# Last pass of a two-layer graph network: the bias of x1 from Pool to VectorE, the shift to the tick's end, ScalarE's norms ahead of its gelus

**Profiler page.** How to read it: one execution, slowest core, us unless ns; L and a number is a source line. 1 busy time by engine, 2 the same in 40 slices (tenths; PEclk the granted TensorE clock), 3 DMA queues, 4 the chain that set the end, 5 groups by cost and what they waited for, 6 DMA issues and landing times. The chain is left out here.

```text
span 2076.4 us, 30521 instructions
## 1 busy us (share of the span) xinstructions
PE 1561.9 (75%) x9094; PEld 1236.5 (60%) x9094; DVE 1131.7 (55%) x4673; ACT 1004.0 (48%) x2550; POOL 1374.6 (66%) x1288
## 2 busy tenths in 40 slices
PE   0567777777748777887674799998899857878785
PEld 0356665666636666675553477777777736656564
DVE  0455556555613222233221688787777528787886
ACT  0355656565622222232220588887787524454454
POOL 0617777777767777777776567777777745555553
PEclk9778878888868888898886799999998978888887
DMA  7996877854429999996662688888777467777773
GB/s 196 243 249 181 219 209 210 217 154 140 113 67 289 280 283 285 309 304 198 209 190 60 207 272 256 272 273 267 257 261 256 152 227 257 250 262 240 256 263 108
DMA packets 371978, 464.19 MB, mean 224 GB/s; under 512 B 258292, under 2 KB 284148, under 8 KB 371752
## 3 DMA queue, kind: packets, MB, share of 16 engines
q1 hardware_dynamic: 327912, 385.10, 61.6%
q0 software_dynamic: 43904, 77.15, 13.2%
HBM read 260.42 MB, written 205.01 MB: 224 GB/s over the span
## 5 line engine op out<-in xcount | busy, mean ns | idle before, releaser
L451 PE MATMUL psum<-ones,ident 128*128 128x512 f32 x468 | 235.2, 646 | 132.6 <-PEq L412 49.4
L477 POOL DMA_INDIRECT work<-in_x,src_i x196 | 195.2, 996 | 111.4 <-issue 111.1
L482 POOL DMA_INDIRECT first<-work,half_i x196 | 196.4, 1002 | 103.5 <-issue 58.5
L477 POOL DMA_INDIRECT work<-second,src_i x196 | 193.0, 985 | 86.2 <-issue 57.6
L721 ACT ACTIVATE work<-work,shift,rstd 128x96 f32<-128x96 f32 (+1 forms) x392 | 150.2, 454 | 195.5 <-DVE shift L690 195.5
L477 POOL DMA_INDIRECT work<-first,src_i x196 | 196.6, 1003 | 70.7 <-issue 58.5
L482 POOL DMA_INDIRECT third<-work,row_i x196 | 197.8, 1009 | 59.9 <-issue 56.5
L482 POOL DMA_INDIRECT second<-work,half_i x196 | 197.6, 1008 | 59.7 <-issue 58.8
L451 PEld LDWEIGHTS psum<-ones,ident 128*128 128x128 f32 x468 | 92.5, 210 | 225.3 <-issue 169.6
L1509 POOL TENSOR_TENSOR rstd<-var_eps,minus_half 128x8 f32<-128x8 f32 x49 | 108.7, 2218 | 176.2 <-DVE var_eps L1552 176.2
L470 DVE SCALAR_TENSOR_TENSOR aggs<-follows,aggs,psum 97x128 f32<-97x128 uint8 x585 | 199.0, 340 | 1.2
(11 more groups left out here) (125 smaller groups left out, 3875.0 us busy)
## 6 DMA issues: line engine op xcount, KB each, us to landing
work<-in_x SPq DMA_DIRECT2D x96, 384.0 KB
work<-first SPq DMA_DIRECT2D x48, 768.0 KB
work<-second SPq DMA_DIRECT2D x48, 768.0 KB
both<-work SPq DMA_DIRECT2D x48, 768.0 KB
same<-both SPq DMA_DIRECT2D x48, 768.0 KB
first<-fill SPq DMA_DIRECT2D x25, 750.0 KB, 10.4
second<-fill SPq DMA_DIRECT2D x25, 750.0 KB
third<-zeros SPq DMA_DIRECT2D x25, 750.0 KB
```

Source lines behind the costliest of these rows:

```text
L451: nc.tensor.matmul(by_tile(bank(7, 512)), ident[:, :], ones[:, :].rearrange("p (a i) -> p a i", a=1).broadcast_to([P, Q, P]), start=True, ...
L477: pool.indirect_dma_start(to[:, k, :], None, table, at).then_inc(done, 16)
L482: pool.indirect_dma_start(table, at, of[:, k, :], None).then_inc(done, 16)
```

**Starting point.**

| | before |
|---|---|
| median of three runs | 2079.59 us |
| profiled execution: its own time, and its span | 2078.01 us, 2076.4 us |
| busy, whole kernel: PE, VectorE (DVE), ScalarE (ACT), Pool | 75%, 55%, 48%, 66% |
| last pass, 1900 to 2000 us: PE, DVE, ACT, Pool busy | 80.31, 80.31, 48.63, 52.33 us |
| the same stretch: granted TensorE clock, DMA share, moved | 0.81, 0.75, 254 GB/s |
| DMA by fortieths of the span: highest; in the last pass | 309; 227 to 263 GB/s |

**Computes.**

```python
h = jnp.maximum(_layernorm(x, axis=-1), 0.0)
x = x + _L0_gnn_ref(h, ...)          # x1, after the first layer
h = jnp.maximum(_layernorm(x, axis=-1), 0.0)
x = x + _L1_gnn_ref(h, ...)
# the end of _L1_gnn_ref, where its x is h:
combined = jnp.concatenate([x, aggregated], axis=-1)
update = _gelu(combined @ uW1 + ub1) @ uW2 + ub2
h = x + update
mu = jnp.mean(h, axis=-1, keepdims=True)
var = jnp.mean(jnp.square(h - mu), axis=-1, keepdims=True)
return (h - mu) * jax.lax.rsqrt(var + 1e-05) * ln_g + ln_b
```

**Patch.**

`bias` goes from Pool's program to VectorE's, where it runs behind the add, for the tile two back instead of the newest. VectorE's shift is made at the end of the tick in which the statistics were taken, in place of the beginning of the next one. `hid_rows` and `agg_rows` get four buffers in place of three, and `biased_rows` five in place of seven. ScalarE does the norms of a tick ahead of its gelus.

```diff
@@ -1431,17 +1431,17 @@
             of_masks = same[:, :, :].rearrange("p e i -> p (e i)")
             taken[0] = 0
             in_rows = piece(of_masks, 4, 2 * T * D)
-            hid_rows = piece(of_masks, 3, T * D)
-            agg_rows = piece(of_masks, 3, T * D)
-            biased_rows = piece(of_masks, 7, T * D)
+            hid_rows = piece(of_masks, 4, T * D)
+            agg_rows = piece(of_masks, 4, T * D)
+            biased_rows = piece(of_masks, 5, T * D)
             result_rows = piece(of_masks, 4, T * D)
             taken[0] = 0
             cols = piece(work, 4, H * P)
             OUTS = 5
 
             loaded = [sem(f"u_loaded{s}") for s in range(4)]
-            hid_in = [sem(f"u_hid{s}") for s in range(3)]
-            agg_in = [sem(f"u_agg{s}") for s in range(3)]
+            hid_in = [sem(f"u_hid{s}") for s in range(4)]
+            agg_in = [sem(f"u_agg{s}") for s in range(4)]
             stored = [sem(f"u_stored{s}") for s in range(4)]
             ones_set = sem("u_ones")
             added = sem("u_added")
@@ -1463,15 +1463,15 @@
                 @block.sync
                 def _(sp):
                     def load(n):
-                        s, s3 = n % 4, n % 3
-                        if n >= 3:
-                            sp.wait_ge(turned, 2 * (n - 2))
+                        s = n % 4
+                        if n >= 4:
+                            sp.wait_ge(turned, 2 * (n - 3))
                         for a, b in pieces(n):
-                            sp.dma_start(by_tile(hid_rows[a:b, s3, :], T), rows_of(before, n, a, b))\
-                                .then_inc(hid_in[s3], 16)
+                            sp.dma_start(by_tile(hid_rows[a:b, s, :], T), rows_of(before, n, a, b))\
+                                .then_inc(hid_in[s], 16)
                         for a, b in pieces(n):
-                            sp.dma_start(by_tile(agg_rows[a:b, s3, :], T), rows_of(third, n, a, b))\
-                                .then_inc(agg_in[s3], 16)
+                            sp.dma_start(by_tile(agg_rows[a:b, s, :], T), rows_of(third, n, a, b))\
+                                .then_inc(agg_in[s], 16)
                         if n >= 4:
                             sp.wait_ge(biased, n - 3)
                             sp.wait_ge(product, 2 * (n - 3))
@@ -1492,15 +1492,6 @@
 
                 @block.gpsimd
                 def _(pool):
-                    def bias(n):
-                        p, s = lines(n), n % 4
-                        pool.wait_ge(loaded[s], arrivals(n, 4))
-                        if n >= 7:
-                            pool.wait_ge(result, n - 6)
-                        v = in_rows[0:p, s, :].rearrange("p (t d) -> p t d", t=T)
-                        pool.tensor_tensor(by_tile(biased_rows[0:p, n % 7, :], T), v[:, :, 0:D],
-                                           per_column(lnb[0:p, :], p, T), ALU.add).then_inc(biased, 1)
-
                     def root2(n):
                         s = n % 2
                         pool.wait_ge(var2_done, n + 1)
@@ -1509,18 +1500,28 @@
                         pool.tensor_tensor(rstd2[:, s, :], var_eps2[:, s, :], minus_half[:, :], ALU.pow)\
                             .then_inc(rstd2_done, 1)
 
-                    ticks(STEPS, (0, bias), (3, root2))
+                    ticks(STEPS, (3, root2))
 
                 @block.vector
                 def _(dve):
                     nc.vector.memset(cols[D:W, :, :], 1.0).then_inc(ones_set, 1)
 
                     def add(n):
-                        p, s = lines(n), n % 3
-                        dve.wait_ge(hid_in[s], arrivals(n, 3))
-                        dve.wait_ge(agg_in[s], arrivals(n, 3))
+                        p, s = lines(n), n % 4
+                        dve.wait_ge(hid_in[s], arrivals(n, 4))
+                        dve.wait_ge(agg_in[s], arrivals(n, 4))
                         nc.vector.tensor_tensor(hid_rows[0:p, s, :], hid_rows[0:p, s, :], agg_rows[0:p, s, :],
                                                 ALU.add).then_inc(added, 1)
+
+                    def bias(n):
+
+                        p, s = lines(n), n % 4
+                        dve.wait_ge(loaded[s], arrivals(n, 4))
+                        if n >= 5:
+                            dve.wait_ge(result, n - 4)
+                        v = in_rows[0:p, s, :].rearrange("p (t d) -> p t d", t=T)
+                        nc.vector.tensor_tensor(by_tile(biased_rows[0:p, n % 5, :], T), v[:, :, 0:D],
+                                                per_column(lnb[0:p, :], p, T), ALU.add).then_inc(biased, 1)
 
                     def stats2(n):
                         p, s = lines(n), n % 2
@@ -1573,11 +1574,9 @@
                         dve.wait_ge(scaled, n + 1)
                         dve.wait_ge(biased, n + 1)
                         nc.vector.tensor_tensor(result_rows[0:p, s, :], result_rows[0:p, s, :],
-                                                biased_rows[0:p, n % 7, :], ALU.add).then_inc(result, 1)
-
-                    def step(new, old, shifted, last):
-                        if shifted is not None:
-                            shift2_by(shifted)
+                                                biased_rows[0:p, n % 5, :], ALU.add).then_inc(result, 1)
+
+                    def step(new, loading, old, last):
                         if last is not None:
                             scale(last)
                         if old is not None:
@@ -1590,8 +1589,12 @@
                             moments2(2, old)
                         if new is not None:
                             add(new)
-
-                    at_lags(STEPS, (0, 3, 4, 5), step)
+                        if loading is not None:
+                            bias(loading)
+                        if old is not None:
+                            shift2_by(old)
+
+                    at_lags(STEPS, (0, 2, 3, 5), step)
 
                 @block.scalar
                 def _(act):
@@ -1618,12 +1621,12 @@
                                                             scale=rstd2[0:p, s, t:t + 1])
                             last.then_inc(normed2_done, 1)
 
-                    ticks(STEPS, (1, gelu), (4, normalize2))
+                    ticks(STEPS, (4, normalize2), (1, gelu))
 
                 @block.tensor
                 def _(pe):
                     def turn(n):
-                        p, s = lines(n), n % 3
+                        p, s = lines(n), n % 4
                         pe.wait_ge(added, n + 1)
                         for h in range(2):
                             v = 2 * n + h
```

**Predicted.** VectorE was taken to set the last pass's pace. Removing the blocked shift saves 70 us, biases cost 43 us: 27 us, taken as 30 us with first biases in idle time, giving 2048 us, 8 in 10 between 2016 and 2062.

**After the run.** Change in run time: -3.3%.

The changed kernel takes 2011.43 us (median of four runs, 2009.63 to 2012.86), the kernel before in the same comparison 2078.25 us: a ratio of 0.9667, with a 95% interval of 0.9652 to 0.9682.

What follows compares the result with a forecast made beforehand.

Steps and rivals of the forecast that it cites:

- the main removal: In the last pass, VectorE's shift no longer waits behind Pool's bias: 49 x (1.606 - 0.17) = 70 us less.
- One step of the sum: In VectorE's last-pass tick, add, bias and 1.51 us of power stand in a row, so biases cost 43 us.
- a limit: Transfers in the last pass, at most 309 GB/s, would hold the gain to some 60 us if power ran beside bias.
- the case named beside it: In the last pass Pool's power runs beside VectorE's bias: tick near 6.2 us, gain 70 us or more before transfer limits.
- what the blocked shift cost: VectorE's shift, held by Pool's bias in the last pass: 49 x (1.606 - 0.17) = 70 us.
- what a bias on VectorE takes: A last-pass bias on VectorE costs like the scale, 0.95 us, or 0.87 us from start to start.
- the bias isn't hidden behind the power: In VectorE's last-pass tick, add, bias and 1.51 us of Pool's power follow in a row; tick about 7.07 us.
- The term of 43 us for the biases: The cost of putting the last pass's biases on VectorE: 49 x 0.87 = 43 us.
- ScalarE's order and the later release of buffers: In the last pass, ScalarE's order costs nothing; later release of input rows was named only in the strongest opposing case.
- the feared wait of 0.9 us in each tick: Strongest opposing case: PE, busy 80%, and later input-row release make VectorE wait about 0.9 us per tick; kernel 2090 us.

**Why the prediction was wrong.**

The forecast was 2048 us with a range from 2016 to 2062 us; the kernel takes 2011.43 us. The direction and the main removal were right. One step of the sum was wrong, and so was a limit set on the case named beside it.

**The main cause.** In the kernel before, Pool starts its bias (x1 + ln_b) at the moment when its power (the variance to -1/2) ends, which is when VectorE's shift may start as well. The shift, 0.17 us of work, stood behind the whole bias for 1.77 us in nearly every tick, on the engine that sets the pace. With the bias on VectorE the shift takes 0.17 us, and the bias itself costs next to nothing (42.9 us of work in the pass against 41.1 us less waiting), since it fills time in which VectorE would wait for Pool's power: the wait falls from 1.54 to 0.65 us. The tick falls from 7.80 to 6.19 us. Moving the bias alone, with ScalarE's order and the load buffers as before, took 2009.82 us, so this is all of the gain. Two further runs separate its halves. With seven eighths of the bias cut out the kernel took 2007.97 us, the same, and the wait grew by the 0.70 us that the bias had lost. With the bias moved to where no power is under way it took 2050.34 us.

**Right: what the blocked shift cost.** The prediction put it at 49 x (1.606 - 0.17) = 70 us. The shifts of the pass went from 78.7 to 8.2 us busy, 70.5 us less. With Pool's bias merely held back until VectorE's scale was done, the shift took 0.17 us too, and the kernel took 2039.76 us.

**Right: what a bias on VectorE takes.** Forecast 0.95 us, measured 0.956 us on the mean.

**Wrong: that the bias isn't hidden behind the power.** The prediction took it that add, bias and 1.51 us of power would stand in a row, so that each bias is paid for with 0.87 us, because it read the rows as a rule that two-input operations of the two engines exclude each other from end to end. The rows it gave showed less. They showed that the power isn't done until about 1.51 us after an add that was already running, and that a shift is held by a long Pool operation over 768 elements. What a two-input operation does in the power's last 1.51 us they didn't show, because VectorE stood idle there. Two other ticks of the kernel before did show it, at 1714 and at 1963 us, where the add began a little after the power. The timeline of the first:

```profile
1714.20 1.65 POOL L1509 TENSOR_TENSOR rstd<-var_eps,minus_half 128x8 f32<-128x8 f32 x1 [3.72 <-DVE var_eps L1552]
1714.38 0.96 DVE L1522 TENSOR_TENSOR same<-same 128x768 f32<-128x768 f32 x1 [0.27 <-issue]
```

The add came 0.27 us behind VectorE's last operation, for no wait that the profile shows. It began 0.18 us after the power, took its usual 0.96 us and ended 0.51 us before it; the power took 1.65 us, about what it takes alone. The changed kernel shows the same for the bias: it takes 0.951 to 0.959 us in every one of 49 tiles, and in a steady tick the power ends 1.50 us after the add as if the bias weren't there. The term of 43 us for the biases was therefore the one that failed. The biases did add 42.9 us to VectorE's operations in the pass, and 41.1 us of that came back as less waiting.

**The case named beside it was the one that came.** The prediction gave a tick near 6.2 us if the power ran beside the bias; it is 6.19 us. But it took the transfers to hold that gain to some 60 us, with 309 GB/s, the most in any fortieth of the span before, as a cap. The steady stretch of the pass, from 1700 to 1960 us, moved 319 GB/s with a DMA share of 0.96, and the gain was 67 us. The 309 GB/s had been moved in another pass, around 850 us, where the DMA share was 1.06 by the profile's count: the rate of other transfers was no limit for these.

**Right: ScalarE's order and the later release of buffers cost nothing that shows** (2011.43 us with both, 2009.82 us with the bias moved alone), and the feared wait of 0.9 us in each tick for TensorE or the input rows didn't come: beside the wait for the power, VectorE waited in the pass for transfers at the start (9.4 us), 2.0 us for TensorE and 0.9 us for ScalarE.

**What the two engines share.** The Trainium skill, in "SBUF — State Buffer", section "Who interferes with whom", says that a VectorE instruction with two SBUF inputs contends with a GpSimd instruction that reads SBUF, and that one with at most one SBUF input, outside some faster modes, doesn't. The traces agree: beside Pool's bias the finish (two inputs) takes 1.55 us in place of 0.94 us, the statistics (from PSUM) 1.41 us as always. The Trainium skill, in the section "SBUF: two separate sides" of "SBUF — State Buffer", says that whoever starts first has the shared ports for the whole instruction. For Pool's bias of 768 elements the trace agrees, 1.77 us for a shift of 0.17 us. For the power of 8 elements it doesn't: of the two-input operations, the add above began behind the power and ended 0.51 us before it, and the bias runs through the power's last 1.50 us in its usual 0.96 us. Here the measurement decides: the span of this Pool instruction in the trace isn't the time for which it shuts VectorE out.

**What to carry to other kernels.**

When a short operation on the pacing engine takes ten times what it takes elsewhere, look at what the other engine began in the same instant: moving that start to where the pacing engine reads PSUM gave back 39 us here without moving any work. Before you charge moved work its full duration, ask whether the engine already waits at the place where it lands: behind the add a bias of 0.96 us was free, behind the scale the same bias cost 39 us. And when two rows show that A delays B, don't conclude that B delays C; look for a row in which C runs during B: here two of 49 ticks had one, away from the steady tick that was read. If there is none, leave both cases in the range.

**What the runs showed of the hardware beyond what was expected.**

Pool's power takes 1.64 us where VectorE is quiet and ends about 1.50 us after a VectorE operation that was under way as it began, but in the steady ticks it doesn't hold up the next one. In the one tick in which the add has 106 partitions in place of 128, the power lasts longer. The timeline of the changed kernel there:

```profile
1979.30 0.95 DVE L1513 TENSOR_TENSOR same<-same 106x768 f32<-106x768 f32 x1
1979.46 3.16 POOL L1500 TENSOR_TENSOR rstd<-var_eps,minus_half 128x8 f32<-128x8 f32 x1 [3.90 <-DVE var_eps L1553]
1980.17 0.95 DVE L1523 TENSOR_TENSOR same<-same,lnb 128x768 f32<-128x768 f32 x1
...
1982.65 0.17 DVE L1562 SCALAR_TENSOR_TENSOR shift<-total,rstd 128x8 f32<-128x8 f32 x1 [1.53 <-POOL rstd L1500]
```

Here the power ends 1.50 us after the bias (1982.62 against 1981.12), as if it had waited for both, which the prediction had thought of every tick. It is the same with the bias moved alone (3.16 us), and with seven eighths of the bias left out it is 2.46 us in that tick. In the kernel before, where no bias follows the add, the power beside the add of 106 partitions takes 2.30 us as in a steady tick. It would fit that the power gets in between add and bias where the add has 128 partitions and not here; no run shows that, nor why.

The faster tick also came with a higher granted clock of TensorE, 0.97 against 0.84 in the stretch from 1700 to 1960 us (0.90 with the bias behind the scale). Little of the gain can come from it: VectorE sets the pace in these kernels, and its waits for TensorE in the whole pass were 3.4 us before and 2.0 us after.
